# A fourth slot for loads in a two-pass graph kernel: in the place of u's last two groups for nine row blocks, in the place of two groups of x in the second pass

## The chip, the cores and the metric

The kernel runs on one core of a Trainium2 chip. The metric is the device time of one execution in microseconds (us), read as the median of several runs. The engines are named as in the profile: PE (TensorE), DVE (VectorE), ACT (ScalarE), POOL (GpSimd), SP (SyncE). SP and ACT also issue the DMAs here, each into a queue of its own (SPq and ACTq).

## What is computed

All tensors are float32: `x` and `h` are 8192 x 128, `adj` is 8192 x 8192, `W` is 128 x 128 and `b` has 128 elements.

```python
def layer0(x, adj, h):
    return 0.9 * (adj @ x) + 0.1 * h

def layer1(X, A, W, b):
    A_hat = A + eye(n)
    d_inv_sqrt = A_hat.sum(axis=1) ** (-0.5)
    A_norm = d_inv_sqrt[:, None] * A_hat * d_inv_sqrt[None, :]
    return (A_norm @ X) @ W.T + b

x = layernorm(x + layer0(x, adj, h))
x = layernorm(x + layer1(x, adj, W, b))
```

The second layer needs the first layer's rows, so `adj` enters two products. In the kernel the second product is taken with u, the rows of the first layer, normalised, scaled by `d_inv_sqrt` and already multiplied by W's transpose.

## The kernel before

**Tiles.** The 8192 rows of `adj` are worked in 16 row blocks of 512, its columns in 8 groups of 1024. One *load* brings one row block of one group, 512 x 1024 elements or 2.1 MB, into a *slot* of SBUF (`chunk`, 16 KB a partition). It comes as four DMAs of 512 KB, one for each quarter of the partitions: SP issues two, ACT the other two (`load_quadrants`, L220). A load is used up in 4 *steps* of 256 columns (`SPL` = 4).

**Passes.** `plan` (L27) lists 200 loads. The first pass has 128, all of `adj` row block by row block: every load is multiplied by its group of x, and a load whose group of u is already known also by u (a load "with u", which has twice the matmuls). A group of u is known once two row blocks are finished, so that row block r has r // 2 loads with u among its 8. The second pass has 72, which fetch again those parts of `adj` whose u was not known; its row blocks come in the order 0, 15, 1, 14 and so on, with 8, 1, 8, 1, 7, 2, ... loads.

**A step** goes through four engines. DVE transposes it in 32 x 32 pieces (`turn`, L677), back into the slot or, every third step, into a PSUM bank. ACT rounds it to `a_hi` (L552, four buffers). The rest, `a_lo` (three buffers), is subtracted by POOL (L352) or, for the third steps, by DVE (L683). PE multiplies x_hi by a_hi, x_lo by a_hi and x_hi by a_lo (L431, L432, L438), and the same for u. x and u lie in SBUF as such pairs: 8 groups of x, 7 of u (`KEPT`), the eighth group of u in the place of x's first.

**Order.** Each engine runs through the same numbers t (one for each step) and does at t what its offset says: `turn` four steps ahead of PE, `a_hi` three, `a_lo` two. The work that ends a row block (layer norm, u, the stores and fetches of 256 KB pieces of `h`, `x`, `resid`, `part` and `out`) stands at offsets from its last step e, and is not changed. SP stores at e + 13 and e + 17 and fetches at e + 21 in the first pass. In the second pass it stores `out` at e + 13 (L300) and at e + 17 waits until that has landed, and then fetches `part` and `resid` into the same buffers (`fetch_second`, L295 and L296). ACT scales the fetched `h` at t = e - 4 of the next block (L556).

**Slots.** There are 3. Load k goes into slot k % 3, at t = 4 (k - 3) + 3, and SP and ACT wait there until load k - 3 has been transposed and POOL is done with its last step:

```python
def issue_slot(k):
    return SPL * (k - SLOTS) + SPL - 1
...
    past = SPL * (k + 1)
    eng.wait_ge(lo_pool, sbuf_steps(past))
    eng.wait_ge(turned, past)
```

ACT comes to the issue of load k at t = 4 (k - 3) + 3 behind `a_hi` of step t + 3. That is the third step of load k - 2, which must have landed and been transposed three times by then.

**Start.** SP issues the x groups 0 and 1, `W`, `b` and the loads 0 to 2, then group g of x at t = 4g - 14 (L263), where it waits for DVE to have lowered group g - 2. POOL prepares every group of x (L344, L346) during the first row block.

## Time and profile before

| | |
|---|---|
| median of 3 runs | 1772.84 us (1771.0 to 1773.11) |
| the profiled execution | 1776.85 us |
| its span | 1775.1 us |
| busy: PE / DVE / POOL / ACT | 89% / 75% / 76% / 55% |
| moved by DMA | 454.45 MB, mean 256 GB/s |
| the two load queues' issues | 400 of 512 KB each; 8.6 us (ACTq) and 8.1 us (SPq) to landing |

The span runs from the first to the last instruction of the profiled execution. The profile cuts it into slices and gives for each the busy time of each engine, the granted clock of PE, the busy share of the 16 DMA engines (which can pass 1, since packets of two queues overlap) and GB/s. A view of waits lists which engine was idle before an instruction and what ended it; the chain of waits follows the work that ended last back through its releasers.

### The profile page before, as it was taken

Reading aid. Unit: us, or ns where it says so; the run is one execution under the profiler, and the core shown is the slowest. Engines: PE = TensorE matmul, PEld = TensorE weight load, DVE = VectorE, ACT = ScalarE, POOL = GpSimd, SP = SyncE. Lnnn points to the kernel's source line nnn. Section 1 sums busy time; section 2 is a strip of 40 time slices with the busy share of each in tenths; the row PEclk is TensorE's granted clock in tenths of the full one; section 3 lists DMA queues with packets and bytes.
Section 4 is the critical chain, followed back from the end, with each engine's and each line's share of the span. In section 5 each row is a group of like instructions: output and inputs, shape, how many; then the busy total and the mean of one; then the engine's idle time right before and its main releaser. Section 6 shows DMA issues by size and latency. Waiting matters only on the chain.

```text
span 1775.1 us, 20072 instructions
## 1 busy us (share of the span) xinstructions
PE 1584.5 (89%) x6625; PEld 1183.8 (67%) x6625; DVE 1334.1 (75%) x1490; ACT 969.6 (55%) x1131; POOL 1347.1 (76%) x686
## 2 busy tenths in 40 slices
PE   2788899999999999999999999998788878888786
PEld 1465676777777777777777777776555555555554
DVE  3987888788787767676666665558879878889886
ACT  2565666566565455554445444446556556555554
POOL 3998888788887777677666656658777878788786
PEclk9999999999999999999999999999999999999998
DMA  8999999999999889788777876779999999999995
GB/s 208 268 275 288 300 286 294 266 265 288 265 281 261 249 238 271 218 235 246 209 208 203 240 205 191 217 198 281 274 287 277 288 291 282 286 299 279 285 287 154
DMA packets 466055, 454.45 MB, mean 256 GB/s; under 512 B 15136, under 2 KB 457760, under 8 KB 465952
## 3 DMA queue, kind: packets, MB, share of 16 engines
q1 hardware_dynamic: 254752, 243.44, 50.0%
q10 hardware_dynamic: 211200, 209.74, 41.1%
q8 instruction: 52, 0.85, 0.2%
q14 instruction: 51, 0.42, 0.1%
HBM read 440.53 MB, written 12.58 MB: 255 GB/s over the span
## 4 chain that ended last, share of the span: by engine, by line
PE 48%; DMA 18%; DVE 15%; issue 9%; POOL 6%; ACT 4%; ACTq 1%; SPq 0%; DVEq 0%; POOLq 0%
DMA chunk<-in_adj_dram 17%; PE acc_x L438 10%; PE acc_x L431 9%; PE acc_x L432 9%; DVE chunk L677 6%; PE acc_u L431 6%; PE acc_u L432 6%; PE acc_u L438 6%; POOL a_lo L352 5%; DVE a_lo L683 3%; DVE a_ps L677 3%; ACT a_hi L552 2%; ACT rowbuf L589 1%; DVE stats L698 1%; ACTq L224 1%
## 5 line engine op out<-in xcount | busy, mean ns | idle before, releaser
L352 POOL TENSOR_TENSOR a_lo<-chunk,a_hi 128x1024 fp32r<-128x1024 f32 x534 | 1274.9, 2405 | 392.7 <-PE acc_u L438 211.9
L552 ACT ACTIVATE a_hi<-chunk 128x1024 fp32r<-128x1024 f32 x534 | 565.3, 1059 | 560.7 <-DVE chunk L677 334.2
L677 DVE STREAM_TRANSPOSE chunk<-chunk 128x1024 f32<-128x1024 f32 x534 | 652.2, 1221 | 73.7 <-DMA chunk<-in_adj_dram 73.3
L683 DVE TENSOR_TENSOR a_lo<-a_ps,a_hi 128x1024 fp32r<-128x1024 f32 x266 | 323.5, 1216 | 278.5 <-PE acc_u L438 215.7
L431 PE MATMUL acc_x<-a_hi,x_hi 128*128 128x512 f32 x1152 | 465.5, 404 | 11.6 <-ACT a_hi L552 11.5
L438 PE MATMUL acc_x<-a_lo,x_hi 128*128 128x512 f32 x1152 | 425.0, 419 | 56.0 <-POOL a_lo L352 47.5
L432 PE MATMUL acc_x<-a_hi,x_lo 128*128 128x512 f32 x1152 | 462.3, 401 | 0.0
L552 ACT ACTIVATE a_hi<-a_ps 128x1024 fp32r<-128x1024 f32 x266 | 272.3, 1024 | 179.1 <-PE acc_u L438 100.8
L677 DVE STREAM_TRANSPOSE a_ps<-chunk 128x1024 f32<-128x1024 f32 x266 | 325.6, 1224 | 47.0 <-DMA chunk<-in_adj_dram 46.8
L438 PEld LDWEIGHTS acc_x<-a_lo,x_hi 128*128 128x128 f32 x1152 | 208.7, 190 | 146.2 <-POOL a_lo L352 86.6
L431 PEld LDWEIGHTS acc_x<-a_hi,x_hi 128*128 128x128 f32 x1152 | 218.8, 190 | 72.2 <-issue 13.3
L432 PEld LDWEIGHTS acc_x<-a_hi,x_lo 128*128 128x128 f32 x1152 | 218.7, 190 | 55.8
L438 PE MATMUL acc_x<-a_lo,u_hi 128*128 128x512 f32 x448 | 156.3, 431 | 56.5 <-POOL a_lo L352 51.6
L431 PE MATMUL acc_x<-a_hi,u_hi 128*128 128x512 f32 x448 | 183.4, 409 | 6.6 <-ACT a_hi L552 6.3
L432 PE MATMUL acc_x<-a_hi,u_lo 128*128 128x512 f32 x448 | 180.5, 403 | 0.0
L431 PE MATMUL acc_u<-a_hi,u_hi 128*128 128x512 f32 x448 | 180.1, 402 | 0.0
L432 PE MATMUL acc_u<-a_hi,u_lo 128*128 128x512 f32 x448 | 179.4, 400 | 0.0
L438 PE MATMUL acc_u<-a_lo,u_hi 128*128 128x512 f32 x448 | 179.0, 400 | 0.0
L438 PEld LDWEIGHTS acc_x<-a_lo,u_hi 128*128 128x128 f32 x448 | 76.4, 191 | 112.0 <-POOL a_lo L352 90.0
L431 PEld LDWEIGHTS acc_x<-a_hi,u_hi 128*128 128x128 f32 x448 | 85.6, 191 | 33.4 <-issue 9.8
L432 PEld LDWEIGHTS acc_x<-a_hi,u_lo 128*128 128x128 f32 x448 | 85.6, 191 | 21.4
L438 PEld LDWEIGHTS acc_u<-a_lo,u_hi 128*128 128x128 f32 x448 | 84.2, 188 | 23.1 <-issue 1.4
(54 smaller groups left out, 616.2 us busy)
## 6 DMA issues: line engine op xcount, KB each, us to landing
chunk<-in_adj_dram ACTq DMA_DIRECT2D x400, 512.0 KB, 8.6
chunk<-in_adj_dram SPq DMA_DIRECT2D x400, 512.0 KB, 8.1
rowbuf<-in_x_dram SPq DMA_DIRECT2D x32, 128.0 KB, 5.7
rowbuf<-in_L_gnn_h_dram SPq DMA_DIRECT2D x16, 256.0 KB, 9.2
rowbuf<-in_x_dram SPq DMA_DIRECT2D x16, 256.0 KB, 10.1
resid<-rowbuf SPq DMA_DIRECT2D x16, 256.0 KB, 8.1
part<-rowbuf SPq DMA_DIRECT2D x16, 256.0 KB, 8.8
rowbuf<-part SPq DMA_DIRECT2D x16, 256.0 KB, 7.7
```

What stands on the lines that cost most here:

```text
L224: eng.dma_start(chunk[q * Q:(q + 1) * Q, k % SLOTS, :, :], adj_d[load.row, :, :, col:col + QCOLS]).then_inc(loaded[k % SLOTS], 16)
L352: nc.gpsimd.tensor_tensor(a_lo[:, s % LOS, :, :], a_view(s), a_hi[:, s % HIS, :, :].bitcast(fp32), ALU.subtract).then_inc(lo_pool, 1)
L431: nc.tensor.matmul(bank[:, :], high[:, tile + t, :], moving, start=first and t == 0, stop=False)
L432: nc.tensor.matmul(bank[:, :], low[:, tile + t, :], moving, start=False, stop=False)
L438: done = nc.tensor.matmul(bank[:, :], high[:, tile + t, :], moving, start=False, stop=closes and t == PAIR - 1)
L552: nc.scalar.activation(a_hi[:, s % HIS, :, :], source, ACT.Copy).then_inc(hi_ready, 1)
L589: done = nc.scalar.activation(buffer[:, r * F:(r + 1) * F], buffer[:, r * F:(r + 1) * F], ACT.Identity, scale=rstd[:, n % 2, r:r + 1], bia ...
L677: nc.vector.transpose(to, a_view(s)).then_inc(turned, 1)
L683: nc.vector.tensor_tensor(a_lo[:, s % LOS, :, :], a_ps[:, :].rearrange("p (b k) -> p b k", k=PAIR * Q), a_hi[:, s % HIS, :, :].bitcast(fp3 ...
L698: done = nc.vector.bn_stats(stats[:, r, :], buffer[:, r * F:(r + 1) * F])
```

## The change

The table of slots is written out when the program is built. Load k takes, among the slots open to it, the one whose last user is the oldest, and is issued at the t at which that user's place is released. A fourth slot, `chunk_early`, is open to the loads of row blocks 0 to 8 (k < 72). It lies over the last two kept groups of u (5 and 6), which are first written after row block 11. Another, `chunk_late`, is open from load 127 on. It lies over groups 1 and 2 of x, whose last use is load 123. So that a slot's 16 KB are two whole groups, the hi and lo parts of a group now stand side by side (`xs`, `us`) instead of in tensors of their own. Loads 72 to 126 have three slots as before. Computation, steps and the row blocks' work are the same.

```diff
@@ -86,8 +86,22 @@
     def sbuf_steps(s):
         return s - psum_steps(s)
 
-    def issue_slot(k):
-        return SPL * (k - SLOTS) + SPL - 1
+    EARLY, LATE = SLOTS, SLOTS + 1
+    EARLY_LOADS, LATE_LOADS = 9 * GROUPS, BLOCKS * GROUPS - 1
+    LATE_FREE = SPL * (BLOCKS * GROUPS - 4)
+    slot_of, user_of, use_no, issue_at = [], [], [], []
+    for k in range(len(LOADS)):
+        slots = [*range(SLOTS), *[EARLY] * (k < EARLY_LOADS), *[LATE] * (k >= LATE_LOADS)]
+        users = [max([i for i in range(k) if slot_of[i] == slot], default=-1) for slot in slots]
+        user, slot = min(zip(users, slots))
+        slot_of.append(slot)
+        user_of.append(user)
+        use_no.append(sum(slot_of[i] == slot for i in range(k)))
+        at = SPL * user + SPL - 1 if user >= 0 else LATE_FREE + 1 if slot == LATE else -1
+        issue_at.append(max([at] + issue_at[-1:]))
+    LAST_EARLY = max(k for k in range(len(LOADS)) if slot_of[k] == EARLY)
 
 
     TAKE, BACK, MIX_IN, ROOT, STATS, DEVIATION, INVERT, SCALES, SCALED, NORMAL = 1, 2, 3, 4, 4, 5, 6, 7, 8, 9
@@ -121,11 +135,14 @@
-        x_hi = sb("x_hi", [P, GROUPS * TILES, F], f32r)
-        x_lo = sb("x_lo", [P, GROUPS * TILES, F], f32r)
-        u_hi = sb("u_hi", [P, KEPT * TILES, F], f32r)
-        u_lo = sb("u_lo", [P, KEPT * TILES, F], f32r)
+        GROUP_BYTES = 2 * TILES * F * 4
+        x_at = -(-nc.sbuf_base // 32) * 32
+        xs = sb("xs", [P, GROUPS, 2, TILES, F], f32r)
+        u_at = -(-nc.sbuf_base // 32) * 32
+        us = sb("us", [P, KEPT, 2, TILES, F], f32r)
+        chunk_early = nc.alloc_sbuf_tensor_at("chunk_early", [P, RB, QCOLS], fp32, offset=u_at + (KEPT - 2) * GROUP_BYTES)
+        chunk_late = nc.alloc_sbuf_tensor_at("chunk_late", [P, RB, QCOLS], fp32, offset=x_at + GROUP_BYTES)
...
@@ -211,25 +228,37 @@
+        def wait_place(eng, k):
+            if user_of[k] >= 0:
+                wait_slot_free(eng, user_of[k])
+            elif slot_of[k] == LATE:
+                eng.wait_ge(multiplied, LATE_FREE)
+        def slot_view(k):
+            if slot_of[k] < SLOTS:
+                return chunk[:, slot_of[k], :, :]
+            return chunk_early[:, :, :] if slot_of[k] == EARLY else chunk_late[:, :, :]
-                eng.dma_start(chunk[q * Q:(q + 1) * Q, k % SLOTS, :, :],
-                              adj_d[load.row, :, :, col:col + QCOLS]).then_inc(loaded[k % SLOTS], 16)
+                eng.dma_start(slot_view(k)[q * Q:(q + 1) * Q, :, :],
+                              adj_d[load.row, :, :, col:col + QCOLS]).then_inc(loaded[slot_of[k]], 16)
-            return chunk[:, s // SPL % SLOTS, :, col:col + PAIR * Q]
+            return slot_view(s // SPL)[:, :, col:col + PAIR * Q]
...
@@ -311,8 +339,8 @@
                     if t == SPL * g - 14:
                         load_x(g)
                 for k in range(SLOTS, len(LOADS)):
-                    if t == issue_slot(k):
-                        wait_slot_free(sp, k - SLOTS)
+                    if t == issue_at[k]:
+                        wait_place(sp, k)
                         sp.wait_ge(act_issues, k - SLOTS + 1)
                         load_quadrants(sp, k, SP_QUADRANTS)
                 if t == 22:
@@ -609,6 +636,8 @@
                 high, _ = u_tiles(row // 2)
                 if row == BLOCKS - 1:
                     act.wait_ge(multiplied, PASS_STEPS)
+                elif row // 2 == KEPT - 2:
+                    wait_slot_free(act, LAST_EARLY)
                 nc.scalar.activation(high[:, half * HALF:(half + 1) * HALF, :], rows_of(aux[:, :]),
                                      ACT.Copy).then_inc(uh_ready, 1)
 
...
```

The same two lines of the issue loop change on ACT, and the accesses to x, u and the slots go by the new names.

On SP at the start of the program, behind the issues of load 2 (the first row of `chunk` is load 3; `rowbuf<-in_x` are groups 2 to 4 of x), before:

```order
L263 DMA rowbuf<-in_x_dram 32x8x128 [waits xl_ready]
L263 DMA rowbuf<-in_x_dram 32x8x128 x3
L263 DMA rowbuf<-in_x_dram 32x8x128 [waits xl_ready]
L263 DMA rowbuf<-in_x_dram 32x8x128 x3
L263 DMA rowbuf<-in_x_dram 32x8x128 [waits xl_ready]
L263 DMA rowbuf<-in_x_dram 32x8x128 x3
L224 DMA chunk<-in_adj_dram 32x16x256 [waits act_issues,turned,lo_pool]
L224 DMA chunk<-in_adj_dram 32x16x256
```

and now:

```order
L291 DMA rowbuf<-in_x_dram 32x8x128 [waits xl_ready]
L291 DMA rowbuf<-in_x_dram 32x8x128 x3
L291 DMA rowbuf<-in_x_dram 32x8x128 [waits xl_ready]
L291 DMA rowbuf<-in_x_dram 32x8x128 x3
L253 DMA chunk_early<-in_adj_dram 32x16x256 [waits act_issues]
L253 DMA chunk_early<-in_adj_dram 32x16x256
L291 DMA rowbuf<-in_x_dram 32x8x128 [waits xl_ready]
L291 DMA rowbuf<-in_x_dram 32x8x128 x3
```

Load 3 moved ahead of group 4 of x, and waits for no slot any more. Behind it each load is issued at the release at which the load before it was issued.

On SP near the end of the first pass, behind the store of `part` of row block 14, before:

```order
L283 DMA part<-rowbuf 128x512 [waits part_ready]
L224 DMA chunk<-in_adj_dram 32x16x256 [waits act_issues,turned,lo_pool]
L224 DMA chunk<-in_adj_dram 32x16x256
L274 DMA rowbuf<-in_L_gnn_h_dram 128x4x128 [waits v_turned,resid_stored]
L275 DMA rowbuf<-in_x_dram 128x4x128
L224 DMA chunk<-in_adj_dram 32x16x256 [waits act_issues,turned,lo_pool]
L224 DMA chunk<-in_adj_dram 32x16x256
```

and now:

```order
L311 DMA part<-rowbuf 128x512 [waits part_ready]
L253 DMA chunk_late<-in_adj_dram 32x16x256 [waits act_issues,multiplied]
L253 DMA chunk_late<-in_adj_dram 32x16x256
L253 DMA chunk<-in_adj_dram 32x16x256 [waits act_issues,turned,lo_pool]
L253 DMA chunk<-in_adj_dram 32x16x256
L302 DMA rowbuf<-in_L_gnn_h_dram 128x4x128 [waits v_turned,resid_stored]
L303 DMA rowbuf<-in_x_dram 128x4x128
L253 DMA chunk<-in_adj_dram 32x16x256 [waits act_issues,turned,lo_pool]
L253 DMA chunk<-in_adj_dram 32x16x256
```

Load 127 stands at t = 497 in `chunk_late`, with a wait for PE's step 495; the next load's issue, which had been load 127's, now carries load 128, and the fetch of `h` and `x` stands behind one load more.

## Rows read from the trace of the kernel before

**Rows 1.** Page of the profile, the span in 40 slices: PE busy in tenths, GB/s moved.

```profile
PE   2788899999999999999999999998788878888786
GB/s 208 268 275 288 300 286 294 266 265 288 265 281 261 249 238 271 218 235 246 209 208 203 240 205 191 217 198 281 274 287 277 288 291 282 286 299 279 285 287 154
```

**Rows 2.** Windows by stage: busy us (and instructions) of each engine, clock, DMA share, GB/s.

```profile
core 0: us, PE busy (x) PEld busy (x) DVE busy (x) ACT busy (x) POOL busy (x), PEclk, DMA share, GB/s
43.00:99.00 56.00, 42.45 (x162) 30.41 (x161) 49.23 (x39) 31.25 (x32) 55.70 (x29) 0.97 1.01 268
99.00:164.00 65.00, 52.58 (x208) 36.58 (x207) 52.06 (x55) 38.71 (x46) 54.85 (x29) 1.00 1.04 285
164.00:225.00 61.00, 53.77 (x243) 39.11 (x242) 52.20 (x56) 39.69 (x48) 54.25 (x28) 1.00 1.02 288
225.00:284.00 59.00, 54.98 (x221) 41.03 (x220) 50.99 (x54) 38.94 (x46) 52.65 (x27) 0.97 1.05 298
284.00:352.00 68.00, 64.20 (x290) 48.36 (x289) 52.59 (x57) 40.03 (x48) 54.41 (x29) 1.00 0.95 269
352.00:416.00 64.00, 60.64 (x255) 46.22 (x254) 51.08 (x54) 38.86 (x46) 54.37 (x28) 1.00 0.98 278
416.00:479.00 63.00, 62.29 (x286) 48.14 (x285) 52.33 (x57) 38.76 (x47) 50.27 (x26) 1.00 0.99 278
546.00:1181.00 635.00, 635.00 (x2782) 498.86 (x2781) 412.98 (x437) 316.43 (x375) 428.84 (x217) 1.00 0.79 224
1181.00:1753.00 572.00, 470.76 (x1844) 328.70 (x1843) 481.99 (x602) 326.82 (x370) 457.51 (x224) 0.99 1.01 283
1753.00:1775.10 22.10, 10.72 (x44) 7.26 (x42) 10.38 (x21) 8.61 (x15) 11.69 (x9) 0.87 0.08 24
```

**Rows 3.** Waits of DVE in the second pass, 1181 to 1755 us: us in total, times, longest.

```profile
DVE chunk L677 <- DMA chunk<-in_adj_dram: 39.4, 24, 4.1
DVE a_ps L677 <- DMA chunk<-in_adj_dram: 29.6, 14, 3.7
```

**Rows 4.** Waits of DVE in row blocks 1 to 5, 99 to 416 us.

```profile
DVE chunk L677 <- DMA chunk<-in_adj_dram: 23.9, 11, 3.4
DVE a_ps L677 <- DMA chunk<-in_adj_dram: 14.9, 10, 3.1
```

**Rows 5.** Chain of waits, 1495 to 1525 us: start us, us, what.

```profile
1495.80 0.37 ACTq L224
1496.20 12.47 DMA chunk<-in_adj_dram
...
1519.20 0.37 ACTq L224
1519.60 12.43 DMA chunk<-in_adj_dram
```

**Rows 6.** Windows of 2 to 22 us in the second pass, columns as in Rows 2.

```profile
1516.00:1530.00 14.00, 12.54 (x48) 8.51 (x48) 11.20 (x10) 7.31 (x7) 11.49 (x5) 1.00 1.09 308
1578.00:1600.00 22.00, 17.81 (x68) 11.71 (x67) 17.39 (x15) 10.53 (x11) 16.53 (x8) 1.00 1.10 310
...
1600.00:1602.00 2.00, 1.34 (x7) 0.75 (x6) 1.30 (x2) 1.66 (x2) 2.00 (x2) 1.00 0.52 111
1624.00:1626.00 2.00, 1.71 (x7) 1.05 (x6) 1.08 (x2) 1.89 (x2) 1.84 (x2) 1.00 0.56 115
```

**Rows 7.** Waits of SP's queue in the second pass.

```profile
SPq L295 <- DMA out_dram<-rowbuf: 30.6, 13, 3.9
```

**Rows 8.** DMA issues of the row blocks' pieces: KB each, median us to landing.

```profile
rowbuf<-in_L_gnn_h_dram SPq DMA_DIRECT2D x16, 256.0 KB, 9.2
out_dram<-rowbuf SPq DMA_DIRECT2D x16, 256.0 KB, 9.4
```

**Rows 9.** Timeline of POOL at the third group of x.

```profile
33.86 1.88 POOL L344 TENSOR_TENSOR rowbuf<-rowbuf 128x1016 f32<-128x1016 f32 x1 [4.72 <-DMA rowbuf<-in_x_dram]
```

More of the change, by code:

```diff
@@ L156, in graph_resnorm_kernel @@
         aux = pb("aux", [P, ROWS])
-        loaded = [sem(f"loaded{i}") for i in range(SLOTS)]
+        loaded = [sem(f"loaded{i}") for i in range(SLOTS + 2)]
         x_loaded = [sem(f"x_loaded{i}") for i in range(2)]
@@ L251, in u_tiles @@
         def u_tiles(group):
-            if group < KEPT:
-                return u_hi[:, group * TILES:(group + 1) * TILES, :], u_lo[:, group * TILES:(group + 1) * TILES, :]
-            return x_hi[:, 0:TILES, :], x_lo[:, 0:TILES, :]
+            kept, at = (us, group) if group < KEPT else (xs, 0)
+            return kept[:, at, 0, :, :], kept[:, at, 1, :, :]
         @block.sync
@@ L450, in step @@
                         pe.wait_ge(xl_ready, load.group + 1)
-                    tiles = slice(load.group * TILES, (load.group + 1) * TILES)
-                    acc.append((acc_x[load.row % 2], x_hi[:, tiles, :], x_lo[:, tiles, :]))
+                    acc.append((acc_x[load.row % 2], xs[:, load.group, 0, :, :], xs[:, load.group, 1, :, :]))
                     begin.append(s == job.begin)
@@ L544, in raise_x @@
                 act.wait_ge(x_ones, g + 1)
-                nc.scalar.activation(x_hi[:, g * TILES:(g + 1) * TILES, :], x_raw(g), ACT.Copy).then_inc(xh_ready, 1)
+                nc.scalar.activation(xs[:, g, 0, :, :], x_raw(g), ACT.Copy).then_inc(xh_ready, 1)
             def make_hi(s):
@@ L630, in _ @@
                 for k in range(SLOTS, len(LOADS)):
-                    if t == issue_slot(k):
-                        wait_slot_free(act, k - SLOTS)
+                    if t == issue_at[k]:
+                        wait_place(act, k)
                         act.sem_inc(act_issues, 1)
@@ L663, in lower_x @@
                 dve.wait_ge(xh_ready, g + 1)
-                tiles = slice(g * TILES, (g + 1) * TILES)
-                nc.vector.tensor_tensor(x_lo[:, tiles, :], x_raw(g), x_hi[:, tiles, :].bitcast(fp32),
+                nc.vector.tensor_tensor(xs[:, g, 1, :, :], x_raw(g), xs[:, g, 0, :, :].bitcast(fp32),
                                         ALU.subtract).then_inc(xl_ready, 1)
@@ L670, in turn @@
                 if s % SPL == 0:
-                    dve.wait_ge(loaded[k % SLOTS], 16 * QN * (k // SLOTS + 1))
+                    dve.wait_ge(loaded[slot_of[k]], 16 * QN * (use_no[k] + 1))
                 if to_psum(s):
```

## The prediction

> **What bounds the kernel now.** The page's slices come first: the time divides into three stages [rows 1]. PE is at nine tenths and the DMA near 280 GB/s in the first quarter, then PE is full for some 750 us while the DMA rate falls to about 200, and in the last third PE drops to eight tenths while the DMA stands at 280 to 300 again. The windows by stage say the same in numbers [rows 2]. From 416 to 1181 us, row blocks 6 to 15 of the first pass, PE is busy but for 0.7 us in 63 and then without a gap: another slot can give nothing there, it can only let that stage begin earlier. In row blocks 1 to 5 (99 to 416 us) and in the second pass (1181 to 1753 us) no engine is full: in the second pass DVE has 482 us of 572, PE 471, POOL 458, and the DMA share is 1.01.
>
> Is that share a full DMA? The short windows tell [rows 6]. In stretches of 14 and 22 us with loads always queued the share is 1.09 to 1.10 at 308 to 310 GB/s; between them lie windows of 2 us at 0.52 and 0.56 with 111 and 115 GB/s. The DMA therefore runs dry for moments, and its mean of 283 GB/s is 8% under what it can do. DVE's waits show who pays: 69.0 us of waiting for loads in the second pass [rows 3], 38.8 us in row blocks 1 to 5 [rows 4].
>
> The chain of waits shows why it runs dry [rows 5]: ACT issues a load at 1495.80, its DMA is on the chain for 12.47 us, then the steps follow, and at 1519.20 ACT issues the load that takes the released place. This ring is closed in 23.4 us and carries three loads, 7.8 us each, which is the stage's pace (572 us / 72 loads = 7.9). ACT comes to the issue of load k only behind the third step of load k - 2, so at most one load is still in flight by then, and any delay of an engine leaves the queues empty.
>
> **The change, part by part.** With four slots load k is issued behind the third step of load k - 3, so two are in flight, one whole load (2.1 MB, 6.9 us at the rate below) more. The ring through four loads would close at 23.4 / 4 = 5.9 us a load if nothing else bound, so the ring goes, and the next bound is late: the DMA's own rate. What rate? The best stretch of a whole row block is 298 GB/s [rows 2], the best short one 310 [rows 6]. I take 303, between them, since the stages are long and hold stores and fetches as the first does, while the queues should be as full as in the second; 298 and 310 stay as ends.
>
> *Second pass.* 572 us x 283 GB/s = 161.9 MB are moved from 1181 to 1753 us [rows 2]. The late slot is filled while PE bounds, so one load (2.1 MB) is already there: 159.8 MB / 303 = 527 us. I add 3 us, since at the stage's start all slots are full and the DMA idles until the first release. 530 against 572 is -42 us. Ends: 310 gives 515 + 3, -54; 298 gives 536 + 3, -33. The cover is there: DVE's 482 us of work fit into 530. The last 22.1 us behind the last landing [rows 2] stay.
>
> *Row blocks 1 to 3* (99 to 284 us, 185 us) moved 65 x 285 + 61 x 288 + 59 x 298 = 53.7 MB. In row block 0 POOL is busy for 55.7 of 56 us [rows 2], so nothing is won there, but the extra slot fills: 51.6 MB / 303 = 170 us, -15 (ends -12 and -19, and by POOL's 162 us of work never over -23). *Row blocks 4 and 5* (284 to 416) have two loads with u of eight; the DMA would need 36.1 MB / 303 = 119 us, but PE has 124.8 us of work in 132, so they give -7 at most. I take all of it, as loads pile up while PE works on a load with u. Both: -22, with ends -15 and -30. That all of it arrives at the end follows from PE being full afterwards.
>
> *Start.* Load 3 is now issued at t = -1, and ACT's half of it shares the DMA with x's third group, on which POOL waits 4.72 us before 33.86 [rows 9]. That half is 1 MB, 3.5 us at 303 GB/s, and a part of it will go ahead of x: +1, ends 0 and +4. From there POOL is busy, so the delay isn't hidden.
>
> *At nothing:* the waits that appear. ACT's wait for load 71 before it writes group 5 of u comes two row blocks after load 71 was used; the wait for PE's step 495 at t = 497 stands behind an `a_hi` that had to wait for step 496 already. The new layout of x and u changes no shape: each matmul still reads 128 contiguous columns. PE's clock is 0.97 or above in all stages but the tail [rows 2]. Behind SP's issues stand its stores and fetches. In the DMA's queue these now have a load more before them: `h` lands 9.2 us after its issue [rows 8], which becomes about 16, while ACT wants it 7 steps later, at 170 / 24 = 7.1 us a load after 12.4 us. So ACT will stand still for some 3 us in a row block. The load behind it is in flight meanwhile, and POOL with 162 / 24 = 6.7 us of work a load has 0.4 us in each to make it up, so I put it at nothing; it is why I don't take 310.
>
> The sum: -22 - 42 + 1 = -63 us. The profiled execution, 1776.85 us with a span of 1775.1, would take 1714; it is 4.0 us above the median of 1772.84, and on the median the forecast is **1710 us** (ends: -15 - 33 + 4 = -44, 1729; -30 - 54 = -84, 1689).
>
> **Rivals.** *The rows' pieces in the queue (slower).* SP waits at e + 17 in the second pass until a store of `out` issued four steps earlier has landed, 30.6 us in 13 waits [rows 7], behind a landing time of 9.4 us [rows 8]. With one load more ahead of each store every one of 15 waits grows by 6.9 us, to 9 us. If SP's queue is empty by then, each costs its 6.9 us: +104 against -63, 1814 us; from 4.2 us a wait on, the change loses. For it: SP cannot issue anything while it waits. Against it: the load due at e + 16 is issued before the wait and stands behind the store, 6.9 us of work for the queue, and SP is free again as soon as the store has landed. The Trainium skill (DMA: Bandwidth & Descriptors, Queues, rings and completion order) says that each DMA engine consumes the descriptors of a queue in ring order; that is the rule that speaks against this change, and by it a store can't overtake the loads, while the load behind it covers the wait by the same rule.
>
> *The engines take over.* DVE is idle for 90 us of the second pass, 69 of it for loads; the other 21 us and the hiccups of the row blocks' work may grow as the loads come closer, so that half of the gain is lost: -31, 1742 us. For it: DVE would have 482 of 530 us, 91%, and its steps hang on ACT, POOL and PE through three and four buffers.
>
> *Nothing.* If packets slow down as more are queued, the rate stays at 283: no change, 1773. Against it are the full stretches at 308 and 310.
>
> *The DMA isn't the bound at all.* If a deeper queue raised the rate until DVE's work binds, the second pass would take 482 us: -90 - 22 + 1, 1662 us. Against it: no full stretch passes 310 GB/s. The Trainium skill (same page, Specifications) gives about 358 GB/s as a core's share of the HBM, and by it, as an estimate, the stage would move its bytes in 446 us and DVE would bind. The trace doesn't agree: its full stretches end at 310.
>
> **Chances.** Forecast 0.70, engines 0.15, nothing 0.05, SP's queue 0.06, no DMA bound 0.04. A measurement of this kernel can tell 0.2%, 3.5 us, from no change. Faster by more: 0.70 + 0.15 + 0.04 = 0.89; within: 0.05; slower: 0.06. The range goes from 1690, the forecast's lower end, to 1742, its upper end and the second rival.
>
> **What would show it.** Right: DVE's waits for loads in the second pass fall from 69 to under 35 us; its DMA share rises from 1.01 to 1.07 or more with about 300 GB/s, and it lasts about 530 us; row blocks 1 to 5 take about 295 us instead of 317; the PE stage keeps its 765 us; landing times of loads grow by about 7 us. Wrong: SP's waits for `out` turn up as DVE's waits for loads; DVE waits for ACT or PE instead, at a DMA rate below 295; or the share goes to 1.10 and the time doesn't move.

## The result and the profile after

| | before | changed |
|---|---|---|
| median beside it | 1771.92 us (4 runs) | 1728.07 us (4 runs, 1720.62 to 1736.12) |
| ratio, 95% interval | | 0.9754 [0.9714, 0.9794] |
| profiled execution / span | 1776.85 / 1775.1 us | 1722.83 / 1721.0 us |

The change makes the kernel faster, by 44 us on the medians and by 54 us between the two profiled executions. The forecast was 1710 us, 63 less: the sign and the ring that the change opens are right, and 9 to 19 us of the gain did not come. The profile shows from which stage they are missing.

The page of the changed kernel: engines' busy time, the slices that answer [rows 1], and the shares of the chain that ended last.

```profile
PE 1575.3 (92%) x6625; PEld 1189.1 (69%) x6625; DVE 1329.8 (77%) x1490; ACT 970.3 (56%) x1131; POOL 1347.0 (78%) x686
...
PE   2789999999999999999999999999988988888886
...
GB/s 242 272 291 310 304 294 308 264 269 294 276 255 277 247 199 256 240 218 239 237 215 212 235 198 193 213 238 235 314 309 318 325 311 314 306 302 307 290 312 125
...
PE 53%; DVE 11%; POOL 11%; issue 10%; DMA 9%; ACT 4%; SPq 1%; ACTq 0%; POOLq 0%; DVEq 0%
```

In the second pass the DMA now moves 290 to 325 GB/s in the full slices, where it had moved 274 to 299. The windows by stage (same columns as [rows 2], row blocks 1 to 5, the PE stage, the second pass, its end):

```profile
97.00:153.00 56.00, 50.99 (x209) 37.45 (x209) 51.97 (x56) 38.33 (x45) 55.09 (x29) 1.00 1.08 303
153.00:214.00 61.00, 53.97 (x235) 39.51 (x234) 51.78 (x56) 39.85 (x49) 53.46 (x29) 0.94 1.08 302
214.00:276.00 62.00, 58.79 (x238) 44.28 (x237) 53.23 (x56) 41.10 (x49) 55.88 (x30) 0.97 1.07 304
276.00:340.00 64.00, 60.51 (x277) 46.00 (x276) 50.26 (x55) 38.62 (x47) 52.31 (x27) 1.00 0.95 274
340.00:402.00 62.00, 58.60 (x246) 44.63 (x245) 50.20 (x54) 37.54 (x46) 52.46 (x28) 1.00 0.97 277
402.00:1172.00 770.00, 769.77 (x3375) 603.77 (x3374) 517.24 (x547) 396.72 (x471) 539.69 (x274) 1.00 0.83 234
1172.00:1699.00 527.00, 462.09 (x1842) 330.92 (x1841) 480.81 (x603) 328.04 (x371) 458.46 (x224) 0.98 1.08 303
1699.00:1721.00 22.00, 11.16 (x45) 7.47 (x44) 9.64 (x20) 8.03 (x14) 10.95 (x9) 0.88 0.08 24
```

The second pass takes 527 us (forecast 530) at 303 GB/s (the rate that was put in). In the first pass, though, row blocks 1 to 5 still take 305 us instead of the forecast 295. PE's tail of each row block marks the blocks more sharply than windows do. It has four matmuls, x28 from row block 0 to row block 6, and the row gives the start of the first and of the last. Before:

```profile
L479 PE MATMUL row_ps<-ident,rowbuf x28: 272/273/332, 106.9 to 491.5; 128*128 128x128 f32 x28
...
L479 PE MATMUL row_ps<-ident,rowbuf x16: 272/273/332, 106.9 to 293.5; 128*128 128x128 f32 x16
```

and after:

```profile
L506 PE MATMUL row_ps<-ident,rowbuf x28: 271/273/338, 106.5 to 482.4; 128*128 128x128 f32 x28
...
L506 PE MATMUL row_ps<-ident,rowbuf x16: 272/273/338, 106.5 to 285.9; 128*128 128x128 f32 x16
```

Row block 0 ends 0.4 us earlier; row blocks 1 to 3 take 179.4 instead of 186.6 us (-7.2), and 4 to 6 take 196.5 instead of 198.0 (-1.5). That makes 9.1 us, and everything behind it in the first pass is shifted by just that. The other 45 us of the 54.1 between the spans are the second pass and its end.

Who still waits there? DVE for loads, 1172 to 1701 us, in answer to [rows 3]:

```profile
DVE chunk L705 <- DMA chunk<-in_adj_dram: 15.7, 11, 3.5
DVE chunk_late L705 <- DMA chunk_late<-in_adj_dram: 5.9, 3, 2.4
DVE a_ps L705 <- DMA chunk_late<-in_adj_dram: 1.5, 2, 1.3
DVE a_ps L705 <- DMA chunk<-in_adj_dram: 0.2, 1, 0.2
```

That is 23.3 us for 69.0. In row blocks 1 to 5, where DVE had waited 38.8 us [rows 4], no wait for a load is left at all. But a wait has come there that the kernel before doesn't have: in row block 1 ACT stands still for the fetched pieces of `h` and `x`, and POOL behind it.

```profile
ACT rowbuf L583 <- DMA rowbuf<-in_x_dram: 4.6, 1, 4.6
...
POOL rowbuf L385 <- ACT rowbuf L583: 3.3, 1, 3.3
```

SP's own waits in the second pass, in answer to [rows 7], went the other way:

```profile
SPq L323 <- DMA out_dram<-rowbuf: 69.7, 13, 8.0
```

It is 69.7 us in 13 waits where it had been 30.6, and the longest has grown from 3.9 to 8.0 us. SP's timeline around one such wait:

```profile
1537.38 2.90 SPq L253 DMA_DIRECT2D chunk<-in_adj_dram  x1
1547.54 0.34 SPq L323 DMA_DIRECT2D rowbuf<-part  x1
1547.92 0.43 SPq L324 DMA_DIRECT2D rowbuf<-resid  x1
1548.47 8.03 SPq L253 DMA_DIRECT2D chunk<-in_adj_dram  x4
```

The first row is the second of SP's two issues of load 180, and takes 2.9 us by itself. ACT issued its half of load 181 at 1541.80; SP's came at 1548.47, 6.7 us later, behind the wait for `out`. DVE pays at the first step of both loads, for SP's half each time: of load 180 (issued by both at 1536.1) ACT's half landed at 1550.4 and SP's at 1554.6, of load 181 at 1557.7 and 1563.9.

```profile
1554.65 1.25 DVE L705 STREAM_TRANSPOSE chunk<-chunk 128x1024 f32<-128x1024 f32 x1 [3.46 <-DMA chunk<-in_adj_dram]
...
1563.90 1.25 DVE L705 STREAM_TRANSPOSE chunk<-chunk 128x1024 f32<-128x1024 f32 x1 [0.76 <-DMA chunk<-in_adj_dram]
```

The landing times of all loads in `chunk_late` lean the same way: SP's halves take 11.5 us at the median, ACT's 10.0. (The four DMAs of a load share one semaphore, so that the profile deals its landings out by the order of issue.)

```profile
chunk_late<-in_adj_dram ACTq DMA_DIRECT2D x38, 512.0 KB, 10.0
chunk_late<-in_adj_dram SPq DMA_DIRECT2D x38, 512.0 KB, 11.5
```

Over all loads from 1190 to 1690 us the two are nearer, 11.0 us on SP and 10.6 on ACT, and 10.8 and 10.9 in the second profile of the same kernel: it is single loads that come late, not one queue as a whole.

Three questions were open. Why did the first pass give 9 us and not 21? What does SP's wait cost now? And what bounds the second pass, the DMA's rate or the engines?

### The profile page after: what moved, and what is told of

It reads as the page before. It is cut to its first block, busy times and chain, and to the rows that moved or that the text cites. A ratio compares the mean times of both kernels' runs of the same rounds, so it can differ in the third digit from the quotient of the medians.

```text
span 1721.0 us, 20073 instructions
## 1 busy us (share of the span) xinstructions
PE 1575.3 (92%) x6625; PEld 1189.1 (69%) x6625; DVE 1329.8 (77%) x1490; ACT 970.3 (56%) x1131; POOL 1347.0 (78%) x686
## 4 chain that ended last, share of the span: by engine, by line
PE 53%; DVE 11%; POOL 11%; issue 10%; DMA 9%; ACT 4%; SPq 1%; ACTq 0%; POOLq 0%; DVEq 0%
PE acc_x L466 12%; PE acc_x L459 10%; PE acc_x L460 10%; POOL a_lo L380 10%; PE acc_u L459 6%; PE acc_u L466 6%; PE acc_u L460 6%; DMA chunk<-in_adj_dram 4%; DVE chunk L705 3%; DVE a_lo L711 3%; DVE a_ps L705 2%; ACT a_hi L579 2%; DMA chunk_late<-in_adj_dram 2%; DMA out_dram<-rowbuf 2%; ACT rowbuf L616 1%
## 5 line engine op out<-in xcount | busy, mean ns | idle before, releaser
L380 POOL TENSOR_TENSOR a_lo<-chunk,a_hi 128x1024 fp32r<-128x1024 f32 x435 | 1039.6, 2408 | 302.3 <-PE acc_u L466 209.7
L705 DVE STREAM_TRANSPOSE chunk<-chunk 128x1024 f32<-128x1024 f32 x435 | 530.5, 1220 | 20.7 <-DMA chunk<-in_adj_dram 20.6
L459 PE MATMUL acc_x<-a_hi,xs 128*128 128x512 f32 x1152 | 466.1, 405 | 10.8 <-ACT a_hi L579 10.7
L460 PE MATMUL acc_x<-a_hi,xs 128*128 128x512 f32 x1152 | 463.2, 402 | 0.0
L466 PE MATMUL acc_x<-a_lo,xs 128*128 128x512 f32 x1152 | 423.2, 417 | 42.3 <-POOL a_lo L380 38.1
L466 PEld LDWEIGHTS acc_x<-a_lo,xs 128*128 128x128 f32 x1152 | 210.2, 190 | 126.9 <-POOL a_lo L380 72.8
L459 PEld LDWEIGHTS acc_x<-a_hi,xs 128*128 128x128 f32 x1152 | 219.2, 190 | 70.4 <-issue 10.3
L460 PEld LDWEIGHTS acc_x<-a_hi,xs 128*128 128x128 f32 x1152 | 219.2, 190 | 56.2
L466 PE MATMUL acc_x<-a_lo,us 128*128 128x512 f32 x448 | 155.3, 428 | 43.3 <-POOL a_lo L380 36.3
L459 PE MATMUL acc_x<-a_hi,us 128*128 128x512 f32 x448 | 182.5, 407 | 0.2
L460 PE MATMUL acc_x<-a_hi,us 128*128 128x512 f32 x448 | 180.7, 403 | 0.0
L459 PE MATMUL acc_u<-a_hi,us 128*128 128x512 f32 x448 | 180.1, 402 | 0.0
L460 PE MATMUL acc_u<-a_hi,us 128*128 128x512 f32 x448 | 179.4, 400 | 0.0
L466 PE MATMUL acc_u<-a_lo,us 128*128 128x512 f32 x448 | 179.0, 400 | 0.0
## 6 DMA issues: line engine op xcount, KB each, us to landing
chunk_late<-in_adj_dram SPq DMA_DIRECT2D x38, 512.0 KB, 11.5
```

The lines of the kernel that those rows point to most:

```text
L380: nc.gpsimd.tensor_tensor(a_lo[:, s % LOS, :, :], a_view(s), a_hi[:, s % HIS, :, :].bitcast(fp32), ALU.subtract).then_inc(lo_pool, 1)
L459: nc.tensor.matmul(bank[:, :], high[:, tile + t, :], moving, start=first and t == 0, stop=False)
L460: nc.tensor.matmul(bank[:, :], low[:, tile + t, :], moving, start=False, stop=False)
L466: done = nc.tensor.matmul(bank[:, :], high[:, tile + t, :], moving, start=False, stop=closes and t == PAIR - 1)
L705: nc.vector.transpose(to, a_view(s)).then_inc(turned, 1)
```

## The experiments

Where "second pass" stands in what follows, it is the time from PE's last step of the first pass to the end of the span, drain included: 581 us before, 536 us changed. The last 10 us of it follow PE's last step. (The prediction's 572 and 530 run to the last landing, and are some 10 us shorter.)

**The changed kernel again.**

> The changed kernel once more, five rounds, to see its scatter: 1720 to 1736 us in the first four runs, while the kernel before kept to 1771 to 1773. If the scatter is a matter of single stalls in the second pass (SP's queue late, so that a load's second half is late), the profile's second pass will again end between 527 and 545 us after its first transpose. If it is the clock, runs with a lower mean granted clock are the longer ones.

Measured: 1725.17 us (1722.91 to 1728.33), ratio 0.9716 [0.9693, 0.9738]. Each row block is as in the profile after, to within a microsecond; the second pass took 542 us and DVE's waits for loads 29.9 us. The second pass thus gained 45 us in one profile and 39 in the other: this stage scatters by some 6 us from one execution to the next. In both sets the longer runs tend to have the lower mean granted clock (0.993 at 1720.62 us and 0.985 at 1736.12; 0.991 at 1722.91 and 0.988 at 1728.33), but the clock is also lower in stretches where PE has gaps (0.93 from 1540 to 1590 us of the first profile, 1.00 in the stage where PE is full), so that this doesn't tell which comes first.

**The early slot alone.**

```diff
-    EARLY_LOADS, LATE_LOADS = 9 * GROUPS, BLOCKS * GROUPS - 1
+    EARLY_LOADS, LATE_LOADS = 9 * GROUPS, 1 << 20
```

> The early slot alone, three slots from load 72 to the end. PE's end of the first pass came 9.1 us earlier with both slots. If the first pass is bound load by load (POOL on loads without u, PE on loads with u), this kernel gains these 9 us and nothing else: 1763 us. If the early slot also helps the second pass, below 1755. The rival, that the DMA bounds row blocks 2 to 5, would have DVE wait for loads there; none expected.

Measured: 1763.95 us (1763.4 to 1765.59), ratio 0.9937 [0.9916, 0.9958], 11 us less than before, as expected. PE's row for the blocks reads as follows, and DVE's waits for loads in the second pass are 66.1 us, near the 69.0 of before.

```profile
L506 PE MATMUL row_ps<-ident,rowbuf x28: 271/272/273, 105.2 to 480.4; 128*128 128x128 f32 x28
```

**The late slot alone.**

```diff
-    EARLY_LOADS, LATE_LOADS = 9 * GROUPS, BLOCKS * GROUPS - 1
+    EARLY_LOADS, LATE_LOADS = 0, BLOCKS * GROUPS - 1
```

> The late slot alone: three slots until load 127. With the early slot alone the first pass ended 11 us earlier for PE and the second took as long as before (578.8 against 581.2 us from PE's end of the first pass to the end of the last step's work). If the parts add up: the first pass ends within 1.5 us of before (1194.8), the second takes 536 to 542 us, and the time is 1734 to 1738 us. If the late slot's gain leans on the early one, above 1742.

Measured: 1739.31 us (1734.22 to 1749.33), ratio 0.9811 [0.978, 0.9842]; the first pass is that of the kernel before, and the second takes 538 us. The profile is of the fastest of the four runs. By the ratios the parts are 11 us (0.63%) and 34 us (1.89%) of some 1775, and both together 44 and 50 in the two measurements, each within some 4 to 7 us: within that they add up.

**Half loads, four slots.** Each load but a slot's first brings half of its rows, so that the output is not computed from the right data, while every wait and all engines' work stay. This answers what would be left if the DMA weren't a bound.

```diff
-                eng.dma_start(slot_view(k)[q * Q:(q + 1) * Q, :, :],
-                              adj_d[load.row, :, :, col:col + QCOLS]).then_inc(loaded[slot_of[k]], 16)
+                part_of = slice(0, RB if use_no[k] == 0 else RB // 2)
+                eng.dma_start(slot_view(k)[q * Q:(q + 1) * Q, part_of, :],
+                              adj_d[load.row, :, part_of, col:col + QCOLS]).then_inc(loaded[slot_of[k]], 16)
```

> Each load but a slot's first brings only half of its rows (8 of 16 pieces); the other half of the slot keeps what the load before left. The DMA traffic of the loads halves, all engines' work stays. What is left is the pace of the engines. Bound load by load: the first pass ends within 3 us of the changed kernel's 1186 us. DMA-bound in row blocks 2 to 5: it ends 10 us or more earlier. The second pass, if the DMA's rate bounds it at 536 us, falls to about 500 us (DVE has 481 us of work); if the engines already bound it, it stays above 525.

Measured: 1692.87 us, ratio 0.9533 [0.9502, 0.9563]. PE's rows of the row blocks, and the window of row block 1 and of the second pass:

```profile
L507 PE MATMUL row_ps<-ident,rowbuf x28: 272/273/273, 106.1 to 477.2; 128*128 128x128 f32 x28
...
L507 PE MATMUL row_ps<-ident,rowbuf x16: 272/273/273, 106.1 to 281.1; 128*128 128x128 f32 x16
...
97.00:153.00 56.00, 51.01 (x209) 37.51 (x208) 50.73 (x55) 38.74 (x46) 54.50 (x29) 1.00 0.66 167
1190.00:1670.00 480.00, 431.16 (x1744) 307.84 (x1742) 462.32 (x581) 316.50 (x359) 440.04 (x216) 1.00 0.66 173
```

No engine waits for a load, the DMA is at two thirds, and still row blocks 1 to 3 take 175.0 us and the second pass 512 us. These are the engines' own paces. Neither of the two values that had been expected came for either stage: the first pass ends 5 us before that of the changed kernel, and 512 lies between 500 and 525. Of the 186.6 us that blocks 1 to 3 took before, a faster supply of loads could never win more than 11.6; of blocks 4 to 6 (196.1 us here, 198.0 before) no more than 1.9. The changed kernel has 7.2 and 1.5 of them.

What it lacks lies in row block 1. The tails of the row blocks 0 and 1, before, changed, and with half loads:

```profile
L479 PE MATMUL row_ps<-ident,rowbuf x8: 272/273/332, 106.9 to 171.6; 128*128 128x128 f32 x8
...
L506 PE MATMUL row_ps<-ident,rowbuf x8: 272/273/338, 106.5 to 166.3; 128*128 128x128 f32 x8
...
L507 PE MATMUL row_ps<-ident,rowbuf x8: 272/273/273, 106.1 to 161.7; 128*128 128x128 f32 x8
```

Row block 1 takes 64.7, 59.8 and 55.6 us; the two blocks behind it take 119.6 changed and 119.4 with half loads. The stop of ACT and POOL for `h` and `x` stands in row block 1 in every kernel with the early slot and full loads (4.5 to 5.1 us on ACT), and neither before nor with half loads. The fetch of `h` landed 13.2 us after its issue and that of `x` behind it 16.7 us; before, they took 11.1 and 14.2.

**Half loads, three slots.** Was it the count of slots that made the ring long, or the DMA's time in it? The slots are those of the kernel before, the loads halved as above.

> Each load but the first in its slot brings only 8 of its 16 row pieces (the other half of the slot keeps what was there, so the output is computed from stale data), with three slots as in the kernel before. With four slots the same took 1693 us: first pass 1180, second 512. Theory A, the ring of three slots was long because of the DMA's time in it: 23.4 us less half of 12.47 is 17.2 us, 5.7 us a load, under the engines' 7.1, so the fourth slot has nothing to give here: second pass 512 to 518 us, row block 1 55 to 57 us, median 1693 to 1700. Theory B, three slots cost something of their own, whatever the bytes, because ACT comes to the issue only behind the third step of the load before last and the engines can't run apart: second pass 525 us or more, 1707 us or more.

Measured: 1693.1 us, ratio 0.9542 [0.9523, 0.9561], second pass 514 us. With half the bytes three slots do as well as four: theory A. Three slots cost nothing of their own once the DMA in the ring is short. How much of the ring's other 11 us with full loads is due to ACT coming late to its issues, this doesn't show.

**The fetch eight steps later.** SP's wait stands in front of the fetch of `part` and `resid`. At e + 25 the store issued at e + 13 has long landed.

```diff
-    ADD2, BACK2, ROWS2, STATS2, DEVIATION2, INVERT2, SCALES2, NORMAL2, STORE2, FETCH2 = 1, 3, 4, 5, 6, 7, 8, 9, 13, 17
+    ADD2, BACK2, ROWS2, STATS2, DEVIATION2, INVERT2, SCALES2, NORMAL2, STORE2, FETCH2 = 1, 3, 4, 5, 6, 7, 8, 9, 13, 25
```

> The fetch of part and resid in the second pass moved from e + 17 to e + 25, so that SP does not stand in the wait for the store of out (69.7 us in 13 waits with four slots, 30.6 before). If SP's wait delays the halves of the loads behind it (the second halves of loads 172, 181, 190, 195 and 199 were issued 3 to 7 us after the first), SP's wait for out falls below 15 us, DVE's waits for loads in the second pass fall from 23 us to under 12, and the time falls by 6 to 12 us against the changed kernel. If the DMA's rate is the bound (303 GB/s at a share of 1.08), the time stays within 3 us.

Measured: 1716.16 us (1712.38 to 1730.62), ratio 0.9677 [0.9647, 0.9707]. SP's wait for `out` is gone:

```profile
SPq L323 <- DMA out_dram<-rowbuf: 1.2, 1, 1.2
```

The second pass took 529 us, and DVE's waits for loads fell from 23.3 to 14.5 us (under 12 had been expected). Run once more:

> The kernel with the fetch at e + 25 and four slots once more, on the same chip as the two above, since its six runs scattered from 1712 to 1731 us: again a median of 1713 to 1720 us.

Measured: 1720.14 us (1718.51 to 1720.99), ratio 0.9683 [0.9671, 0.9696], second pass 536 us. So the wait costs some 5 to 12 us by the medians: the ratios 0.9677 and 0.9683 lie under the changed kernel's 0.9716 and 0.9754. Their intervals still touch the one around 0.9716 (its lower end is 0.9693), and this profile alone would not have told the kernels apart (536 us for both).

**ACT stores `out`, the fetch at e + 25.** SP's queue moved 243.4 MB in the whole run and ACT's 209.7. Here the 4.2 MB of `out` go to ACT.

```diff
             def store_rows(j):
-                sp.wait_ge(normal_ready, BLOCKS + j + 1)
-                sp.dma_start(out_v[SECOND[j].row], rows_of(rows_buffer(j))).then_inc(out_stored[j % 2], 16)
...
+                for j in second_at(t, STORE2):
+                    act.wait_ge(normal_ready, BLOCKS + j + 1)
+                    act.dma_start(out_v[SECOND[j].row], rows_of(rows_buffer(j))).then_inc(out_stored[j % 2], 16)
```

> As the kernel with the fetch moved to e + 25, and ACT issues the stores of out in the second pass instead of SP, so that the two queues carry 80 and 76 MB there instead of 85 and 72. If SP's queue is the longer one and bounds the loads' second halves, 3 to 8 us less than with the fetch moved alone. If the 16 DMA engines' sum binds, the same within 3 us, or slower where ACT's issue (0.5 us, 16 times) delays its a_hi.

Measured: 1707.82 us (1703.9 to 1711.74), ratio 0.9623 [0.9607, 0.9638], second pass 520 us, DVE's waits for loads 6.2 us. That is 8 to 12 us less than with the later fetch alone, where 3 to 8 had been expected. And again, beside the kernel that follows:

> The same kernel as before with ACT's stores and the fetch at e + 25, again, on the chip of the other three runs, so that they can be set against it. If its gain over the changed kernel is one of the kernel and not of a chip: median 1704 to 1712 us, ratio 0.961 to 0.965, second pass 518 to 524 us. If it was the chip: ratio 0.967 or more.

Measured: 1710.33 us (1707.72 to 1711.65), ratio 0.9638 [0.9624, 0.9653], second pass 524 us. The gain repeats.

**ACT stores `out`, the fetch still at e + 17.** Which of the two edits was it?

> The changed kernel with one difference: ACT issues the 16 stores of out in the second pass (at e + 13), the fetch of part and resid stays at e + 17 on SP. It tells apart what the kernel with ACT's stores and the later fetch gained (second pass 536 to 520 us). Theory A, the balance of the two queues: SP's queue carries 4.2 MB less in the second pass, its halves of the loads no longer land behind ACT's, and that is most of the gain: second pass 524 to 529 us, median about 1714 us, ratio near 0.966, though SP still waits 50 to 70 us for out. Theory B, SP's wait: only the later fetch helps, since SP stands at its wait as before: second pass 534 to 540 us, 1722 to 1728 us, ratio 0.971 to 0.974.

Measured: 1724.56 us (1723.62 to 1725.56), ratio 0.9719 [0.9706, 0.9733], second pass 540 us. As theory B had it, nothing is won over the changed kernel. SP's wait has even grown:

```profile
SPq L323 <- DMA out_dram<-rowbuf: 98.8, 14, 10.1
```

The four kernels together, medians in us:

| | fetch at e + 17 | fetch at e + 25 |
|---|---|---|
| SP stores `out` | 1728.07, 1725.17 | 1716.16, 1720.14 |
| ACT stores `out` | 1724.56 | 1707.82, 1710.33 |

Moving the store is worth nothing while SP stands at its wait, and about 9 us once it doesn't. What the second edit acts through (the bytes moved off SP's queue, or SP's wait for ACT to have scaled the rows, which goes with it) these runs don't separate.

**Five slots in the second pass**, SP stores, fetch at e + 25. A slot more lies over groups 3 and 4 of x from load 130 on.

```diff
...
+    LATER_FREE = SPL * (BLOCKS * GROUPS - 2)
...
-        slots = [*range(SLOTS), *[EARLY] * (k < EARLY_LOADS), *[LATE] * (k >= LATE_LOADS)]
+        slots = [*range(SLOTS), *[EARLY] * (k < EARLY_LOADS), *[LATE] * (k >= LATE_LOADS),
+                 *[LATER] * (k >= LATE_LOADS + 3)]
...
```

> A fifth slot for the second pass over groups 3 and 4 of x, from load 130 on, with the fetch at e + 25 as in the run before. Half loads left 512 us for the second pass as the engines' own pace; with the fetch moved it took 528.8 us at 304 GB/s with 14.5 us of DVE's waits for loads. If single late loads are what is left, the fifth slot hides them: DVE's waits for loads under 5 us, second pass 514 to 520, time 8 to 14 us under that of the kernel with the fetch moved. If the DMA's rate is the bound, it stays within 3 us of it, at a share of 1.08 or more.

Measured: 1720.68 us (1707.3 to 1729.35), ratio 0.9685 [0.9651, 0.9719], the same as with four. The profile is of its fastest run, 13 us under the median. In it no wait for a load is left, but another has come, for the row pieces that stand behind the loads in SP's queue:

```profile
DVE rowbuf L761 <- DMA rowbuf<-resid: 12.0, 2, 10.4
```

**Five slots, ACT stores `out`, fetch at e + 21.**

> Five slots in the second pass (a slot more over groups 3 and 4 of x from load 130 on), ACT stores out, SP fetches part and resid at e + 21. In the kernel with five slots and SP's stores the second pass took 524 us with no wait for loads, but two waits of 10 us each for the fetched row pieces and issues on SP of up to 6.7 us. Theory A, the DMA's rate bounds and a fifth slot has nothing left to win: second pass 518 to 524 us, 1706 to 1714 us, ratio 0.961 to 0.966, as with four slots and ACT's stores. Theory B, the fifth slot was held back by the row pieces alone, and with these fetched earlier the engines' pace of 512 us (measured with half loads) is reached: 512 to 516 us, 1698 to 1703 us, ratio about 0.957. Theory C, more queued loads block the issues further and starve the pieces: second pass over 526 us, over 1716 us.

Measured: 1704.96 us (1702.08 to 1709.53), ratio 0.9611 [0.9592, 0.963], second pass 520 us. This is the fastest version that computes everything, though its interval touches that of four slots with the same store (0.9638 [0.9624, 0.9653] beside it). The second pass and the ratio are those of theory A, and the engines' pace of theory B is not reached. DVE waits for no load and no row piece, and the pass is still 8 us from the 512 of half loads. What DVE waits for there, all groups over a microsecond:

```profile
DVE a_lo L716 <- ACT a_hi L581: 24.5, 24, 2.6
DVE rowbuf L761 <- PE acc_x L468: 4.7, 1, 4.7
DVE a_lo L716 <- PE acc_u L468: 3.9, 1, 3.9
DVE a_lo L716 <- PE acc_x L468: 3.1, 2, 2.5
```

DVE waits 24.5 us for ACT, where with half loads and four slots it is 16.5. ACT's own DMA issues got longer (below); that these hold its `a_hi` up is the likely cause, but no run took them from ACT to show it.

## Why the prediction was right, and where its size was off

**The ring: right.** That the second pass was a ring whose DMA time left the queues empty is shown from both sides: with full loads a fourth slot is worth 34 us there, with half loads it is worth 1 to 2 (514 against 512). The rate rises when the queue is kept full. From 1240 to 1640 us, without the start and the end of the pass: before, changed, with ACT's store and the later fetch, and with five slots (the last line is that kernel's best 50 us):

```profile
1240.00:1640.00 400.00, 324.52 (x1245) 223.65 (x1246) 340.61 (x434) 228.18 (x256) 319.84 (x157) 0.99 1.02 285
...
1240.00:1640.00 400.00, 348.57 (x1362) 247.49 (x1363) 370.50 (x473) 250.46 (x283) 349.76 (x173) 0.98 1.10 310
...
1240.00:1640.00 400.00, 353.88 (x1408) 252.53 (x1407) 381.37 (x489) 256.37 (x290) 360.55 (x177) 1.00 1.10 321
...
1240.00:1640.00 400.00, 354.49 (x1406) 250.59 (x1406) 380.56 (x487) 254.99 (x290) 360.32 (x177) 1.00 1.10 322
...
1440.00:1490.00 50.00, 45.27 (x182) 32.42 (x182) 48.38 (x59) 32.72 (x39) 46.66 (x22) 1.00 1.09 331
```

**Second pass, -42: the number is right, the bound behind it only in part.** It came as -45 in one profile and -39 in the other. The signs that were named for it are there: waits for loads 23.3 us (under 35), a share of 1.08, 303 GB/s, 527 us. The landing times rose by less than the named 7 us: from 1190 to 1690 us a load lands after 10.6 us (ACT) and 11.0 (SP), before after 8.6 and 8.2. But the 303 stood for "the DMA's own rate", with 310 as its upper end, and that it is not: 50 us of the changed kernel (1340 to 1390) run at 323 GB/s, and with five slots at 331. Its mean of 303 is made of such stretches and of others down to 298, with the stops of SP's queue among them. That it met the chosen value is partly luck. Of the 24 us by which this pass stands above the engines' 512, the later fetch and the moved store win back some 16 (520 us).

**Row blocks 1 to 3, -15, and 4 and 5, -7: here the prediction failed.** Measured were -7.2 and, for 4 and 5, -0.9 (130.0 to 129.1 us). Two steps were wrong for the first three blocks. The first is "51.6 MB / 303 = 170 us". It divides a stage's bytes by one rate, as is right where the DMA bounds throughout. The half loads show that the engines need 175.0 us for these three blocks whatever the DMA does: 11.6 us could be won, not 15. The second is a term that was put at nothing, ACT's standing still for `h` behind a deeper queue. It came in row block 1, in about the size that was worked out (16.7 us to the landing of the later piece, 4.6 us of waiting on ACT) but not hidden: POOL stood still for 3.3 us, and the block stands 4.2 us above its pace with half loads. That the stop makes up most of these 4.2 is read from the trace; no run moved this fetch alone. In the other blocks that were forecast it didn't come. The check against POOL's 162 us of busy time, in the prediction "never over -23", was too weak: the stage's work is not one engine's. In loads without u POOL sets the pace, 54.50 of 56 us busy with half loads and 55.09 in the changed kernel, 6.8 us for each of the eight loads. In a load with u it is PE, and the one can't make up for the other, since only three or four steps of `a_hi` and `a_lo` stand between them. The times of the half loads fit this: 175.0 us less 22 x 6.8 leaves 12.7 for each of the two loads with u in blocks 1 to 3, and 129.0 less 12 x 6.8 leaves 11.9 for each of the four in blocks 4 and 5. This split is an estimate; the floor of 175.0 is measured.

*Row blocks 4 and 5* fell by the same fault once more: "PE has 124.8 us of work in 132" was read as 7 us that a load could fill. With half loads these blocks take 129.0 us (281.1 to 410.1), with the changed kernel 129.1. PE's gaps lie in the loads without u, where POOL binds.

DVE's waits misled as well. Its 38.8 us [rows 4] went to nothing, and 9 us of time came. A wait that ends at a load says that the load came last for that instruction on DVE; it says nothing of how far behind POOL and PE were anyway.

**Start, +1 (0 to +4): not contradicted.** By PE's last step of row block 0 it is +1.2 (103.1 to 104.3 us), by the tail behind it -0.4; over all profiles of kernels with the early slot that last step ends between 101.8 and 104.7 us, so that the term can't be told from nothing.

**SP's queue, the rival that was given 0.06.** Its mechanism is there, its price is not. The longest wait went to 8.0 us, near the named 9, but all of them together grew by 39 us (30.6 to 69.7) where the rival had 104, and their cost is the 5 to 12 us that the later fetch wins back. The cover that was named ("the load due at e + 16 is issued before the wait") holds for most of it: the queue isn't empty. But SP's half of the load after that is issued late, by 6.7 us in the timeline above, and of the two loads shown there SP's half lands 4 and 6 us behind ACT's; DVE then waits for it. The forecast counted this as nothing beside a rate of 303; with the wait removed and the store on ACT the 400 us above run at 321 GB/s. The Trainium skill (DMA: Bandwidth & Descriptors, Queues, rings and completion order) has each DMA engine take a queue's descriptors in ring order. The store's landing, 9.8 us before and 12.4 at the median from 1190 to 1690 us after, fits it; the order itself these times don't show.

**The engines take over (0.15), in part.** It was placed in the second pass, where it is not what bound the changed kernel: 512 us would have been open to it. It was true of row blocks 2 to 5, which the prediction had left in part to the DMA. The last 8 us between 520 and 512, with five slots and no wait for loads, are of this kind too.

**No DMA bound at all (0.04)** is out for the changed kernel, where DVE still waits 23.3 us for loads. But what was said against it, that no full stretch passes 310 GB/s, held for three slots only. The engines' pace is 512 us, or 502 to PE's last step, and asks for 159.8 MB / 502 = 318 GB/s (an estimate, from the half loads and [rows 2]). The 321 and 322 of the reordered kernels are thus what the engines call for, and not a limit of the DMA; where that lies no run shows. DVE's 482 us of work, by which that rival was sized, isn't reached with half loads either.

The sum against the span, then: -63 forecast, -54.1 measured. The first pass gave 12 us less (-9.1 instead of -21), the second 3 more. On the medians, -44 and -50, another 4 to 10 us are missing. In the first measurement half of the 10 is the kernel before, whose profiled execution (1776.85 us) lay 4.9 above its median, and half the changed kernel, whose median lies 5.2 above the profiled 1722.83: the other three were at 1720.62, 1733.3 and 1736.12. Why it scatters more than the kernel before stays open; with ACT's store and the later fetch the runs lie within 8 us again (1703.9 to 1711.74).

## What to carry to other kernels

Before a stage's gain is sized by its bytes over the full rate, ask what its engines need with the bytes taken away: not the busiest engine's sum, but the sum over loads of whichever engine is slowest in each, unless the buffers between them are as long as the alternation. A deeper prefetch makes every wait for a landed store in the same issue stream longer, and every small fetch behind the loads lands later; move the wait later before adding the slot, and only then balance the queues. (Fetching the small pieces earlier would be the like remedy; it was not tried here.) The best window of a profile whose queues run dry is no ceiling for a kernel whose queues don't. Halving what a transfer brings, with all waits kept, gives the engines' floor for every stage at once.

## What the runs showed of the hardware

**A DMA's issue takes longer when much is queued.** The rows give min, median and max in ns of SP's load issues from 1190 to 1690 us: before, and after.

```profile
L224 SPq DMA_DIRECT2D chunk<-in_adj_dram x126: 311/333/1836, 1190.7 to 1686.3; - x126
```

```profile
L253 SPq DMA_DIRECT2D chunk<-in_adj_dram x101: 311/487/5922, 1189.8 to 1674.1; - x101
L253 SPq DMA_DIRECT2D chunk_late<-in_adj_dram x34: 311/424/5422, 1213.3 to 1684.4; - x34
```

With half loads in four slots, the same number of issues in flight, it stays shorter (1.6 us at most in `chunk_late`):

```profile
L254 SPq DMA_DIRECT2D chunk<-in_adj_dram x100: 311/393/1192, 1191.7 to 1647.6; - x100
```

And with five slots and the stores on ACT it reaches ACT, whose next `a_hi` stands behind the issue:

```profile
L258 ACTq DMA_DIRECT2D chunk<-in_adj_dram x81: 368/549/3177, 1189.8 to 1660.3; - x81
```

So one issue took up to 5.9 us on SP and 3.2 us on ACT. The issues before and after are of the same size, so that it is what is queued that lengthens them (pieces or bytes, which these runs don't separate), and by the half loads not the number of issues alone. The Trainium skill (Perfetto Trace Analysis, DMA Instruction — HWDGE (DVE, Sync)) says that the time shown for such an issue covers the wait for the descriptor generator's lock and the generating, and not the data's movement. The trace agrees in that the loads' landing comes long after the issue's end; whether the long issues wait for the lock or generate slowly, it doesn't tell.

**The rate of the two queues** was 310 GB/s over 400 us in the changed kernel, 321 with the stores on ACT and the later fetch, and 331 over 50 us with five slots; the best 22 us before had shown 310 [rows 6]. The busy share of the DMA engines doesn't tell these apart: from 1440 to 1490 us it is 1.11 at 298 GB/s where ACT stores and SP still waits, and 1.09 at 331 with five slots. Why the same share moves 11% more is not known.
